# The first two expert layers leave PSUM through ScalarE and are weighted on GpSimd, with the steps of every engine placed anew

## The chip, the cores and the metric

One core of a Trainium2 chip. The metric is the time of one execution of the program on the device, in microseconds, as the median of several runs. The engines are TensorE (PE), VectorE (DVE), ScalarE (ACT), GpSimd (POOL) and SyncE (SP), which here only issues DMAs.

## What is computed

32 images of 16 x 16 pixels with 64 channels pass four residual stages, called a, b, c and d after the layer norms in front of them. The reference, cut to what matters:

```python
x = x + L0_conv(ln(x))      # state-space mixer: project, decay, state, mix, norm, project
t = t + L0_ffn(ln(t))       # mixture of 8 experts, hidden 128
x = x + L1_conv(ln(x))      # divisive normalisation: x / sqrt(3x3 pool of x*x + ...)
t = t + L1_ffn(ln(t))       # mixture of 8 experts, hidden 256

def ffn(xf):                # both, cut down
    w = weights of the two best of 8 gates, 0 for the other six
    for e in range(8):
        h = gelu(xf @ W1[e] + b1[e])
        out = out + w[:, e:e + 1] * (h @ W2[e] + b2[e])
```

Every expert is computed for every token; the gate weights make six of eight results zero.

## The kernel before

The images go in 8 groups g of 4 (1024 tokens). Per group there are two stages of small steps and two expert layers. `ab` is the mixer (centre_a ... mix_out) with the second norm and the first gate (centre_b ... send); `cd` is the pooling (centre_c ... turn_u) with the fourth norm and the second gate (centre_d ... send). The expert layers are written (l, g): (0, g) has 8 slots, one for each expert, (1, g) has 16. In the order of the program they are (0,0), (0,1), (0,2), (1,0), (0,3), (1,1), ..., (0,7), (1,5), (1,6), (1,7): until (0,2) the layers stand alone with gaps between, after it the program is a loop of 24 slots, in which the steps of `ab` and `cd` for later groups are strewn.

**What sets the order.** Every engine runs its own list of instructions, in order, and waits on semaphores. The list is made by `walk` (line 113): it goes through half slots, and at each emits the expert layers' work of that slot, then the final steps, then the steps of `ab` and `cd` whose place in the engine's table (`PE_AT`, `ACT_AT`, `DVE_AT`, `POOL_AT`, `SP_AT`, lines 58 to 81) falls on it. The tables' places are offsets against the start of the group's stage (`ab_start`, `cd_start`, with `AB_SHIFT` and `CD_SHIFT` for single groups). A place is no time: it only says what comes ahead of what on that engine.

**An expert layer.** In a slot TensorE makes the hidden values of one expert in PSUM (`hP`, 8 matmuls, L846), ScalarE takes Gelu into a ring `H` of 8 (L684), and four slots later TensorE multiplies by the second weights into `yP` (L865), two banks, one for each half of the tokens. A pair of experts is a unit j of 4, with two halves hf: 8 units u in a layer. VectorE evacuates a unit in one instruction (L1201): (yP + bias) * WB, into `ACC` for j = 0 and else into one of four buffers `YW`; GpSimd adds `YW` to `ACC` (L550, six times per layer). TensorE's next unit in the bank waits for `scaled`. `final` sums the two experts of each pair by a matmul with `fold` (two halves, on TensorE L698 into `sC`) and VectorE adds the residual (L1215).

**The gate's way.** TensorE `gate`, VectorE `top2` (14 small instructions), ScalarE one Exp, VectorE `weights` (4), TensorE `send` (a transposition, L726), ScalarE copies it (L594), then SP writes it to DRAM (w_scratch) and reads it back spread over the partitions as `WB` (8 DMAs, L440). `WB` is what L1201 multiplies by. Exp and Ln need another table of ScalarE than Gelu; a change of it is an ACT_TABLE_LOAD (L573 to the one, L684 back).

**GpSimd's list** has besides the additions: the variance of each norm (`sums_a` to `sums_d`, L489 and L492, a power that takes 1.65 us), the mixer's power (`y_sums`, L515), two residuals with offsets (`state` L511, `norm_c` L529), the scaling of the pooled norm (`scale`, L533), the low part of the first norm (`norm_a`, L497), and the stores.

## Time and profile before

| | us |
|---|---|
| median of 3 runs | 528.07 (527.76 to 529.21) |
| the profiled execution | 526.9, its span 525.1 |
| PE, DVE, ACT, POOL busy | 457.0, 400.9, 362.7, 250.5 |

The profile page says what each engine was busy with; the trace behind it can be asked for a stretch of time, a line, or the chain of waits that ended last. A row of the timeline is: start in us from the span's start, length in us, engine, line, operation, output <- inputs, form, number of instructions merged into the row, and in brackets how long the engine idled before it and what released it. A row of the chain is: start, length, what. A row that names x8 or x16 is that many instructions in one go. Matmuls are pipelined, so the start of the next row says more than the length of one.

### The profile page before, as it was taken

What the parts mean: (1) busy time and instruction counts of PE and PEld (TensorE: products, weight loads), DVE (VectorE), ACT (ScalarE), POOL (GpSimd) and SP (SyncE); (2) the same over time, 40 slices, a digit from 0 to 9 for tenths busy, and PEclk for the clock granted to TensorE, in tenths of its full rate; (3) what the DMA queues carried; (4) which work ended last, traced back from release to release, by engine and by line L of the source; (5) the groups of instructions that cost most, each with busy time, mean ns of one, the idle gap of its engine ahead of it and who ended that gap; (6) DMA issues with size and microseconds to landing.
All of it is one profiled execution on the core that took longest, in us unless ns stands there. A gap on an engine that the chain in (4) does not pass through costs nothing.

```text
span 525.1 us, 12027 instructions
## 1 busy us (share of the span) xinstructions
PE 457.0 (87%) x4722; PEld 234.3 (45%) x4722; DVE 400.9 (76%) x848; ACT 362.7 (69%) x445; POOL 250.5 (48%) x217
## 2 busy tenths in 40 slices
PE   0467958854999999999999999999998989999995
PEld 0454434432455445544554455445444444444342
DVE  6767487899699969997899878897988676675332
ACT  2236447534787978897789869886788677777751
POOL 3322364381474375736483457343835453624314
PEclk9999968975999999999999999999999999999999
DMA  7000801600580058203830174007600760330341
GB/s 263 1 22 4 181 1 39 147 2 1 132 198 18 1 123 184 63 2 83 198 69 21 33 189 107 22 3 165 162 21 1 165 161 22 85 81 1 91 93 41
DMA packets 17303, 41.99 MB, mean 80 GB/s; under 512 B 2656, under 2 KB 7904, under 8 KB 17120
## 3 DMA queue, kind: packets, MB, share of 16 engines
q1 hardware_dynamic: 16608, 39.13, 30.9%
q0 software_dynamic: 640, 2.10, 1.3%
q8 instruction: 38, 0.62, 0.5%
q14 instruction: 17, 0.14, 0.1%
HBM read 38.60 MB, written 2.62 MB: 78 GB/s over the span
## 4 chain that ended last, share of the span: by engine, by line
PE 44%; DVE 26%; ACT 14%; issue 8%; DMA 3%; POOL 3%; SPq 0%; POOLq 0%; DVEq 0%; ACTq 0%
PE hP L846 18%; PE yP L865 16%; ACT H L684 5%; PE sA L698 5%; ACT L684 3%; ACT L573 3%; PE sC L698 2%; DMA WB<-w_scratch 2%; DVE YW L1201 2%; DVE xcen L957 2%; DVE nacc L1157 1%; DMA w_scratch<-wTs 1%; DVE ACC L1201 1%; POOL stat_b L492 1%; ACT nacc L653 1%
## 5 line engine op out<-in xcount | busy, mean ns | idle before, releaser
L684 ACT ACTIVATE H<-hP,K 128x1024 f32<-128x1024 f32 x192 | 210.0, 1112 | 49.5 <-PE hP L846 48.9
L846 PE MATMUL hP<-xT,w 128*64 128x512 f16 x1536 | 203.8, 388 | 4.8 <-ACT H L684 4.7
L865 PE MATMUL yP<-H,w 128*64 128x512 f32 x768 | 197.6, 595 | 5.4 <-DVE YW L1201 4.4
L550 POOL TENSOR_TENSOR ACC<-ACC,YW 128x512 f32<-128x512 f32 x96 | 128.9, 1359 | 84.6 <-DVE YW L1201 84.6
L846 PEld LDWEIGHTS hP<-xT,w 128*64 128x64 f16 x1536 | 84.4, 112 | 125.3 <-issue 63.4
L1201 DVE SCALAR_TENSOR_TENSOR YW<-yP,K,WB 128x512 f32<-128x512 f32 x96 | 70.3, 744 | 24.0 <-PE yP L865 20.3
L865 PEld LDWEIGHTS yP<-H,w 128*64 128x64 f32 x768 | 50.4, 137 | 33.2 <-issue 10.9
L1201 DVE SCALAR_TENSOR_TENSOR ACC<-yP,K,WB 128x512 f32<-128x512 f32 x32 | 23.5, 747 | 33.1 <-DMA WB<-w_scratch 19.0
L1157 DVE SCALAR_TENSOR_TENSOR nacc<-PAD,K,nacc 128x528 f32<-128x528 f32 x56 | 44.9, 803 | 1.4
L515 POOL TENSOR_TENSOR stat_n<-stat_n,neg_half 128x8 f32<-128x8 f32 x8 | 13.2, 1647 | 56.5 <-DVE stat_n L1105 56.5
L573 ACT ACT_TABLE_LOAD x21 | 26.9, 1283 | 7.8 <-DVE nacc L1157 4.3
L698 PEld LDWEIGHTS sC<-fold,ACC 128*64 128x64 f32 x512 | 21.3, 147 | 21.9 <-issue 17.9
L684 ACT ACT_TABLE_LOAD x22 | 28.2, 1283 | 0.4
L698 PE MATMUL sC<-fold,ACC 128*64 128x64 f32 x512 | 22.2, 233 | 5.1 <-POOL ACC L550 3.5
L579 ACT ACTIVATE xsq<-xcen 128x512 f32<-128x512 f32 x24 | 15.1, 628 | 13.1 <-DVE xcen L957 13.1
L489 POOL TENSOR_SCALAR stat_c<-stat_c 128x8 f32<-128x8 f32 x8 | 1.6, 197 | 46.7 <-DVE stat_c L962 46.7
L619 ACT ACTIVATE ysq<-sA 128x512 f32<-128x512 f32 x15 | 9.0, 597 | 20.0 <-PE sA L698 19.5
L698 PE MATMUL sA<-win,xTa 128*64 128x152 f16 x236 | 14.0, 260 | 7.8 <-ACT proj L606 5.0
L1215 DVE TENSOR_TENSOR X<-sC,X 128x256 f32<-128x256 f32 x32 | 13.4, 418 | 9.4 <-PE sC L698 9.4
L497 POOL TENSOR_TENSOR xsplit<-xcen,xsplit 128x512 f16<-128x512 f32 x8 | 9.3, 1157 | 21.9 <-DVE xsplit L981 21.9
L583 ACT ACTIVATE xTa<-sA 128x1024 f16<-128x1024 f16 x8 | 8.1, 1019 | 16.2 <-PE sA L705 16.2
L533 POOL TENSOR_TENSOR zT<-nacc,xg 128x512 f32<-128x512 f32 x8 | 10.2, 1273 | 17.2 <-ACT nacc L655 17.2
(153 smaller groups left out, 621.1 us busy)
## 6 DMA issues: line engine op xcount, KB each, us to landing
WB<-w_scratch SPq DMA_DIRECT2D x128, 256.0 KB, 5.4
X<-in_x SPq DMA_DIRECT2D x8, 256.0 KB, 5.3
out<-X POOLq DMA_DIRECT2D x8, 256.0 KB, 2.8
WB<-in_m_W SPq DMA_DIRECT2D x1, 1024.0 KB, 9.2
WB<-in_m_W SPq DMA_DIRECT2D x1, 512.0 KB, 6.4
w<-in_m_W SPq DMA_DIRECT2D x1, 512.0 KB, 9.8
w_scratch<-wTs SPq DMA_DIRECT2D x16, 32.0 KB, 2.1
K<-in_consts SPq DMA_DIRECT2D x1, 453.5 KB, 7.0
```

Of the source, the lines that this page charges most:

```text
L515: pool.tensor_tensor(stat["n"][:, 3, :], stat["n"][:, 2, :], neg_half[:, :], ALU.pow)\
L550: pool.tensor_tensor(ACC[ACC_OF[m]][:, cols], ACC[ACC_OF[m]][:, cols], YW[:, u % 4, :], ALU.add).then_inc(summed, 1)
L573: act.preload_act_table_set(EXP_LN)
L579: nc.scalar.activation(d["q"][:, :, :], d["c"][:, :, :], ACT.Square).then_inc(ln_s[L].sem, 1)
L684: nc.scalar.activation(H[:, s % RING, :], hP[s % 2][:, :], ACT.Gelu, bias=b1[l][:, e * ch + c:e * ch + c + 1], scale=1.0 / WS)\
L698: mm = nc.tensor.matmul(ps[b * C:(b + 1) * C], weights[:, b * C:(b + 1) * C], rhs, start=start, stop=stop)
L846: mm = nc.tensor.matmul(hP[s % 2][b * C:(b + 1) * C, hf * HALF:(hf + 1) * HALF], w1[l][:, sp, w, b * C:(b + 1) * C], xT[l][g % 2][:, hf * ...
L865: mm = nc.tensor.matmul(yP[hf][a * C:(a + 1) * C, :], w2[l][:, (2 * j + a) * ch + c, :], H[:, (2 * ch * j + 2 * c + a) % RING, hf * HALF:( ...
L957: v.scalar_tensor_tensor(out=d["c"][:, :, :], in0=per_tile(st[:, 0, :], d["w"]), scalar=-1.0 / d["w"], in1=xin[:, :, :], op0=ALU.mult, op1 ...
L1157: v.scalar_tensor_tensor(out=nacc[:, 0:rows, :], in0=PAD[:, i:i + rows, j:j + SIDE], scalar=taps[:, 3 * i + j:3 * i + j + 1], in1=nacc[:, ...
L1201: v.scalar_tensor_tensor(out=dst, in0=yP[hf][:, :], scalar=b2[l][:, j:j + 1], in1=WB[l][:, j, cols], op0=ALU.add, op1=ALU.mult).then_inc(s ...
L1215: v.tensor_tensor(dst[g % 2][:, t4, :], ps, res[g % len(res)][:, t4, :], ALU.add).then_inc(fin, 1)
```

## The change

For the first two layers in the order (`POS[m] < LIFTED`, that is (0,0) and (0,1)) a unit leaves `yP` by a ScalarE instruction, Identity with the bias b2, into its `ACC` or `YW`, which counts `lifted`; TensorE's next unit in the bank waits for `lifted` in place of `scaled`. GpSimd waits for `lifted` and for `WB`, multiplies in place, counts `scaled`, and then adds as before. VectorE has no part in these 16 units. All tables of places are new, for all groups; so are three shifts: `AB_SHIFT` is 1 for groups 0 and 1, `CD_SHIFT` is 4 for group 0, -2 for 6 and -6 for 7.

```diff
--- before.py
+++ after.py
@@ -56,31 +56,31 @@
 DEPTH = 2
 NO_FINAL = (-1, -1, -1, -1)
 PE_AT = dict(
-    ab=dict(turn_a=3.5, proj0=4.5, proj1=5.5, proj2=7.5, state=17, mixer=19.5, y0=21.5, y1=22.5, y_sums=23.5,
-           mix_out=26, turn_b=35, gate=38.5, send=42.5),
-    cd=dict(turn_c=14.5, pool0=16, turn_u=23, turn_d=27.5, gate=28.5, send=31),
-    final=(14.5, 15.5, 24.5, 26.5))
+    ab=dict(turn_a=5.5, proj0=7.5, proj1=10.5, proj2=12.5, state=21.5, mixer=22, y0=23, y1=25, y_sums=26,
+           mix_out=27, turn_b=37.5, gate=39, send=42.5),
+    cd=dict(turn_c=15.5, pool0=16.5, turn_u=23.5, turn_d=29.5, gate=31, send=36.5),
+    final=(14, 16, 23, 26))
 ACT_AT = dict(
-    ab=dict(sums_a=-16, turn_a=2.5, proj0=4, proj1=5.5, proj2=7, decay=10.5, y0=20.5, y1=21.5, sums_b=27, turn_b=37,
-           top2=39.5, send=41.5),
-    cd=dict(sums_c=9.5, turn_c=14.5, norms=20.5, sums_d=23, turn_d=27, top2=29, send=31.5),
+    ab=dict(sums_a=-13, turn_a=5, proj0=9.5, proj1=10.5, proj2=12, decay=15.5, y0=23, y1=24, sums_b=29.5,
+           turn_b=36.5, top2=39.5, send=41.5),
+    cd=dict(sums_c=11, turn_c=15, norms=21.5, sums_d=24.5, turn_d=29.5, top2=33, send=35.5),
     final=NO_FINAL)
 DVE_AT = dict(
-    ab=dict(centre_a=-18, sums_a=-14.5, norm_a=-5.5, decay=8.5, values=13.5, state=17, mixer=20, y_sums=23.5,
-           mix_out=26.5, centre_b=27, sums_b=29.5, norm_b=32, top2=40, weights=41.5),
-    cd=dict(centre_c=8, sums_c=11, norm_c=12.5, pool0=17, pool1=18, pool2=18, pool3=19.5, turn_u=24, centre_d=24,
-           sums_d=24.5, norm_d=25, top2=28.5, weights=28.5),
-    final=(14, 14.5, 25, 27.5))
+    ab=dict(centre_a=-17, sums_a=-12, norm_a=-4.5, decay=14.5, values=19, state=20, mixer=22, y_sums=25, mix_out=28,
+           centre_b=28, sums_b=30, norm_b=34.5, top2=39, weights=40.5),
+    cd=dict(centre_c=9.5, sums_c=12, norm_c=13.5, pool0=17.5, pool1=18, pool2=19, pool3=19.5, turn_u=23.5,
+           centre_d=24, sums_d=24.5, norm_d=27, top2=32.5, weights=34.5),
+    final=(14, 15, 23.5, 25))
 POOL_AT = dict(
-    ab=dict(sums_a=-11, norm_a=-7.5, state=22.5, y_sums=22.5, sums_b=30),
-    cd=dict(sums_c=9, norm_c=13, scale=20, sums_d=24.5),
+    ab=dict(sums_a=-10, norm_a=-5.5, state=20.5, y_sums=25.5, sums_b=34),
+    cd=dict(sums_c=12.5, norm_c=19, scale=21, sums_d=25.5),
     final=NO_FINAL)
 SP_AT = dict(
-    ab=dict(decay=-18, send=29.5),
-    cd=dict(send=26.5, piece1=46.5, piece2=39, piece3=44.5),
+    ab=dict(decay=7.5, send=32.5),
+    cd=dict(send=28.5, piece1=44.5, piece2=29, piece3=44.5),
     final=NO_FINAL)
-STORE_AT = 34.5
-AB_LEAD = 40.5
+STORE_AT = 25.5
+AB_LEAD = 41
 
 
 def moe_start(layer, g):
@@ -91,8 +91,9 @@
     return moe_start(1, g - 1) + E * CHUNKS[1]
 
 
-AB_SHIFT = (0, 0, 0, 0, 0, 0, 0, 0)
-CD_SHIFT = (0, 0, 0, 0, 0, 0, 0.5, -2.5)
+LIFTED = 2
+AB_SHIFT = (1, 1, 0, 0, 0, 0, 0, 0)
+CD_SHIFT = (4, 0, 0, 0, 0, 0, -2, -6)
 CD_LEAD = 1
 
 
@@ -312,6 +313,7 @@
         gelu_done = sem("gelu_done")
         y_ready = sem("y_ready")
         scaled = sem("scaled")
+        lifted = sem("lifted")
         summed = sem("summed")
         ftr = sem("ftr")
         fin = sem("fin")
@@ -539,7 +541,16 @@
             def moe(m, s):
 
                 unit = y_unit(m, s - 2)
-                l = m[0]
+                l, g = m
+                if unit and POS[m] < LIFTED:
+                    j, hf, _ = unit
+                    u = 8 * POS[m] + 2 * j + hf
+                    cols = slice(hf * HALF, (hf + 1) * HALF)
+                    pool.wait_ge(lifted, u + 1)
+                    if hf == 0:
+                        pool.wait_ge(w_in[l][j], 32 * (g + 1))
+                    dst = ACC[ACC_OF[m]][:, cols] if j == 0 else YW[:, u % 4, :]
+                    pool.tensor_tensor(dst, dst, WB[l][:, j, cols], ALU.mult).then_inc(scaled, 1)
                 if unit and unit[0] >= 1 and unit[2] == CHUNKS[l] - 1:
                     j, hf, _ = unit
                     u = 8 * POS[m] + 2 * j + hf
@@ -670,6 +681,17 @@
             def moe(m, s):
                 l, g = m
                 ch = CHUNKS[l]
+                unit = y_unit(m, s - 1)
+                if unit and POS[m] < LIFTED:
+                    j, hf, _ = unit
+                    u = 8 * POS[m] + 2 * j + hf
+                    act.wait_ge(y_ready, u + 1)
+                    dst = ACC[ACC_OF[m]][:, hf * HALF:(hf + 1) * HALF] if j == 0 else YW[:, u % 4, :]
+                    if j == 0 and m in ACC_BEFORE:
+                        act.wait_ge(ftr, 2 * POS[ACC_BEFORE[m]] + hf + 1)
+                    if j > 0 and u >= 4:
+                        act.wait_ge(summed, sums_until(u - 4))
+                    nc.scalar.activation(dst, yP[hf][:, :], ACT.Identity, bias=b2[l][:, j:j + 1]).then_inc(lifted, 1)
                 if s < E * ch:
                     tables[0] = None
                     n = CHUNK_BASE[m] + s
@@ -859,7 +881,9 @@
                     if g == 0 and j == 0 and hf == 0 and c == 0:
                         pe.wait_ge(loaded[f"w2_{l}"], 16)
                     pe.wait_ge(gelu_done, CHUNK_BASE[m] + 2 * ch * j + 2 * c + 2)
-                    if c == 0 and u >= 2:
+                    if c == 0 and 2 <= u < 8 * LIFTED + 2:
+                        pe.wait_ge(lifted, u - 1)
+                    elif c == 0 and u >= 2:
                         pe.wait_ge(scaled, u - 1)
                     for a in range(2):
                         mm = nc.tensor.matmul(yP[hf][a * C:(a + 1) * C, :], w2[l][:, (2 * j + a) * ch + c, :],
@@ -1183,7 +1207,7 @@
 
                 unit = y_unit(m, s - 1)
                 l, g = m
-                if unit and unit[2] == CHUNKS[l] - 1:
+                if unit and unit[2] == CHUNKS[l] - 1 and POS[m] >= LIFTED:
                     j, hf, _ = unit
                     u = 8 * POS[m] + 2 * j + hf
                     cols = slice(hf * HALF, (hf + 1) * HALF)
```

## Rows read from the trace of the kernel before

**Rows 1.** Busy us by stretch: PE, PEld, DVE, ACT, POOL; granted clock, DMA share, GB/s.

```profile
44.00:80.00 36.00, 27.80 (x320) 15.66 (x318) 25.15 (x54) 19.18 (x26) 15.95 (x14) 0.86 0.30 67
80.00:127.00 47.00, 30.95 (x370) 17.52 (x369) 39.88 (x93) 23.84 (x37) 22.97 (x19) 0.79 0.23 52
...
216.00:271.00 55.00, 54.14 (x592) 27.18 (x590) 47.94 (x103) 45.39 (x57) 31.03 (x26) 1.00 0.38 89
...
381.00:480.00 99.00, 93.28 (x815) 44.79 (x813) 70.01 (x140) 76.01 (x83) 44.37 (x37) 1.00 0.29 71
```

**Rows 2.** The chain that ended last: shares over 60 to 142 us, and pieces.

```profile
by line: issue 11.7%; PE yP L865 5.6%; DVE YW L1201 5.4%; DMA WB<-w_scratch 5.0%; DVE xcen L957 4.9%; PE hP L846 4.7%; PE sA L698 3.9%; DVE nacc L1157 3.8%; DVE X L1116 3.1%; DVE Vs L1082 3.0%; DMA w_scratch<-wTs 2.5%; PE sC L698 2.4%; POOL
...
44.08 1.75 PE hP L846 x8
...
53.04 4.12 DMA WB<-w_scratch
...
89.51 4.08 DMA WB<-w_scratch
...
138.30 0.86 PE hP L846 x8
```

**Rows 3.** Timeline of TensorE, 10 to 136 us.

```profile
73.01 1.12 PE L698 MATMUL sC<-fold,ACC 128*64 128x64 f32 x16 [0.39 <-DVE X L1215]
...
80.11 1.93 PE L846 MATMUL hP<-xT,w 128*64 128x512 f16 x8
...
114.45 1.12 PE L698 MATMUL sC<-fold,ACC 128*64 128x64 f32 x16 [1.22 <-DVE X L1215]
117.06 1.07 PE L705 MATMUL sC<-ident,xsplit 128*64 128x128 f16 x16 [1.49 <-DVE X L1215]
...
127.21 1.93 PE L846 MATMUL hP<-xT,w 128*64 128x512 f16 x8
```

**Rows 4.** Timeline of GpSimd, 0 to 140 us.

```profile
61.27 1.65 POOL L515 TENSOR_TENSOR stat_n<-stat_n,neg_half 128x8 f32<-128x8 f32 x1 [8.40 <-DVE stat_n L1105]
62.89 5.40 POOL L550 TENSOR_TENSOR ACC<-ACC,YW 128x512 f32<-128x512 f32 x4
...
72.15 0.52 POOL L489 TENSOR_SCALAR stat_b<-stat_b 128x8 f32<-128x8 f32 x1
...
106.64 5.84 POOL L550 TENSOR_TENSOR ACC<-ACC,YW 128x512 f32<-128x512 f32 x4
```

**Rows 5.** Timeline of VectorE, 0 to 60 us.

```profile
16.53 0.22 DVE L1066 TENSOR_TENSOR zdt<-proj,K 128x64 f32<-128x64 f32 x1
...
17.31 0.69 DVE L962 TENSOR_REDUCE stat_a<-xsq 128x8 f32<-128x512 f32 x1 [0.30 <-ACT xsq L579]
...
18.55 1.22 DVE L1082 TENSOR_TENSOR Vs<-proj,zdt 128x1024 f32<-128x1024 f32 x1
```

**Rows 6.** Timeline of VectorE, 55 to 140 us.

```profile
108.47 0.74 DVE L1167 TENSOR_TENSOR X<-sC,X2b 128x256 f32<-128x256 f32 x2
...
119.27 0.22 DVE L1066 TENSOR_TENSOR zdt<-proj,K 128x64 f32<-128x64 f32 x1
...
133.93 0.76 DVE L973 TENSOR_TENSOR xnrm<-xcen,stat_c 128x256 f32<-128x256 f32 x2 [0.33 <-POOL stat_c L492]
```

**Rows 7.** Lines by source: duration in ns, least, median, most.

```profile
L550 POOL TENSOR_TENSOR ACC<-ACC,YW x96: 1257/1272/1833, 62.9 to 518.9; 128x512 f32<-128x512 f32 x96
...
L1201 DVE SCALAR_TENSOR_TENSOR YW<-yP,K,WB x96: 735/744/754, 59.5 to 518.1; 128x512 f32<-128x512 f32 x96
...
L620 ACT ACTIVATE yT<-sA x15: 592/592/593, 27.2 to 362.8; 128x512 f32<-128x512 f32 x15
...
L957 DVE SCALAR_TENSOR_TENSOR xcen<-stat_d,X x8: 692/1526/1532, 110.0 to 474.6; 128x512 f32<-128x512 f32 x8
```

**Rows 8.** The page's groups: busy us, mean ns; idle before, releaser.

```profile
L846 PE MATMUL hP<-xT,w 128*64 128x512 f16 x1536 | 203.8, 388 | 4.8 <-ACT H L684 4.7
...
L573 ACT ACT_TABLE_LOAD x21 | 26.9, 1283 | 7.8 <-DVE nacc L1157 4.3 <-DVE zdt L1069 3.2
```

## The prediction

> **What bounds the kernel now.** I read the busy time by stretch first. Between 216 and 271 us, one full period of the loop, TensorE is busy 54.14 of 55 us: there only TensorE's work counts, and the trace leaves 0.9 us per period to be won. In the two stretches before, which the change aims at, TensorE is busy 27.80 of 36 and 30.95 of 47 us, while VectorE has 39.88 of 47 [rows 1]. Then I read the chain that ended last over 60 to 142 us: the evacuations of the expert layers (DVE YW L1201) are 5.4% of these 82 us, or 4.4 us, and the landing of the spread gate weights is 5.0% [rows 2]. So the time is the prologue's length (until some 138 us), plus a loop full of TensorE work, plus a tail. A delay at the end of the prologue is paid in full, since TensorE has the same work left and no gaps to take it in.
>
> TensorE's order gives the marks. Layer (0,0) starts its first hidden matmuls at 44.08, (0,1) at 80.11 and (0,2) at 127.21 [rows 2, 3]; the sixth hidden slot of (0,2) starts at 138.30 [rows 2].
>
> **The change part by part.** The sum goes against the profiled execution, 526.9 us (span 525.1); the three runs have a median of 528.07, 1.2 us more, which I add at the end.
>
> *Taken off VectorE:* 16 evacuations of 0.744 us, 11.9 us [rows 7]. Of these at most the 4.4 us on the chain are time.
>
> *Added to ScalarE:* 16 copies with bias from PSUM. The like copy without bias takes 0.592 us [rows 7], so about 0.65 us (bounds 0.59 and, from the twice as wide Gelu, 1.11 us), 10.4 us in all. ScalarE has 19.18 busy of 36 and 23.84 of 47 us there [rows 1], and its Square and Copy already run between Gelus, so I put this at nothing, and no table load for Identity. Without that cover it would cost the 5 us per layer.
>
> *Added to GpSimd:* 16 in-place products of 128x512, of the shape of its additions: 1.272 us median, 1.257 at least, 1.833 at most [rows 7]; four back to back took 5.40 and 5.84 us [rows 4]. I take 1.30 each. Only GpSimd waits for the spread weights now, and per layer it then has 8 products and 6 additions, 14 x 1.30 = 18.2 us, where before VectorE evacuated beside its additions.
>
> *The start.* The sums of the second group now stand ahead of the first group's decay on VectorE, and their square ahead of the third copy of the projections on ScalarE. VectorE's decay started at 16.53, the sums at 17.31 (0.69 long), the scaled values at 18.55 [rows 5]. From decay to values took 2.0 us, of which ScalarE's square, ahead of the Exp, held up about 0.5. After: decay at 18.0, values 1.5 later at 19.5, **+1.0 us** (0.6 to 1.1), handed on to the layer's start, 45.1.
>
> *Layer (0,0).* The gates' weights land at 53.04 + 4.12 = 57.2 now [rows 2]. After: the step "weights" precedes "state" on VectorE, but the Exp and Ln of the next decay stand ahead of the first Gelu, and the third hidden slot, ahead of the weights' transposition on TensorE, waits for that Gelu. I take 58.0. TensorE no longer waits for this landing: its expert outputs are lifted as they come, and all are through by about 68. GpSimd: 58.0 + 18.2 + 1.7 for the mixer's power, which stands between the products (1.65) [rows 4] = 77.9. In its queue behind the last addition comes the variance of the next group's second norm, which started at 72.15 before [rows 4]; and on TensorE the two final steps, which need the additions, stand ahead of the second and third projections (the second final ran at 73.01) [rows 3]. Both paths lead to the start of (0,1): from that variance to it took 80.11 - 72.15 = 8.0 us; a table load of 1.28 us [rows 8] stood in this path ahead of the copy of the transposed norm and now comes after it, of which I count 0.9. 77.9 + 7.1 = 85.0: **+4.9**, the 1.0 included. The bounds: +3.5 with products of 1.257 and the start's 0.6, +7 with 1.46 (5.84/4) [rows 4].
>
> *Layer (0,1).* From its start to its weights took 13.5 us (80.11 to 89.51 + 4.08) [rows 2, 3]. On VectorE the values (1.22 us [rows 5]), a square sum and the state stood between the steps of this gate; they now come later, but the third slot of TensorE stands in front of the send: I take 0.9 off, 12.6, so 97.6. GpSimd is then still in the variance of the third norm (0.4 us), then 18.2 + 1.65 for the power + 0.8 until its input comes + 1.2 for the residual with its offset: 119.8 for the last addition. The second final ran at 114.45 [rows 3]. Behind it on GpSimd stands the scaling of the pooled norm (as long as an addition, 1.3), then TensorE's turn (0.9), 122.0. From VectorE's next step, 108.47, to TensorE's turn of the fourth norm, 117.06, took 8.6 us [rows 3, 6]. The same chain now has the second norm of group 2 between its steps, in the place of others, so I keep 8.6: 130.6, and 0.9 later (0,2) starts, 131.5 against 127.21: **+4.3**.
>
> *Behind it.* VectorE went from decay to the third norm's product, 119.27 to 135.4, almost without idling [rows 6]. After, the same list starts behind the fourth norm (about 130.4). The last gate's weights, a state and a square sum come later (0.69 for the sum, seven small steps of some 0.25, about 2.5 us [rows 5, 6]), but the 14 small steps of the fourth stage's gate stay in it, now behind the second gate. 130.4 + 16.1 - 2.5 = 144.0. TensorE's transposition of that norm stands ahead of the state and of the sixth slot, so this slot starts at about 145.3, not 138.30: +7.0, and the mixer's product and the fourth stage's send (1.1) are still owed: **+8.1**. If VectorE's early rest lets that list start sooner, 4 us of this stay, as in the step before.
>
> *The loop.* The Exp of both gates and of the decay now share one visit to the Exp table: 2 visits per period instead of 3, each with two loads of 1.28 us [rows 8]. ScalarE isn't the bound, but TensorE waited 4.7 us for Gelus in all [rows 8]; a quarter of that and something in the tail, **-1.1**. Bounds: -5 (all of the loop's gaps), +4 (below). The SP queue's pieces of weights, moved to just behind their send, wait for the previous group's products before the next image load can be issued; that load is needed a period later, nothing.
>
> Sum: 526.9 + 8.1 - 1.1 = 533.9; by the median of the runs 528.1 + 7.0 = **535.1 us**.
>
> **A rule that speaks against it.** VectorE's centring of the fourth stage takes 0.692 us at least and 1.526 at the median [rows 7]: it stretches beside GpSimd's additions. The Trainium skill, "SBUF — State Buffer", section "SBUF: two separate sides", says why: VectorE with two SBUF inputs and GpSimd hold one port pair by turns, the later one blocked for a whole instruction. The trace agrees with it here: 0.83 us more is less than one addition. By the rule the time would be that of the blocking rival below, by the trace's usual rows the sum above.
>
> **The rivals.** *VectorE's relief pays.* If GpSimd's longer queue stays hidden, the 4.4 us of evacuations on the chain go, the start costs 1.0, the loop stays: 528.1 - 3.4 = 524.7. For it: VectorE was 85% busy from 80 to 127 and TensorE idle 16 us [rows 1]. It decides where GpSimd's 14 steps end when its additions did, at 72.1: at (72.1 - 58.0 - 1.7)/14 = 0.89 us a step. Against it: the shortest in 96 is 1.257 [rows 7].
>
> *The two engines block each other.* With GpSimd at work without a gap, every VectorE step of the pooling and the norms with two inputs in SBUF stands against it. If all 28 steps took 1.46 in place of 1.30, 4.5 us more: 539.6. For it: the 5.84 us of four additions, beside the pooling [rows 4]. Against it: the evacuation that reads PSUM takes 0.744 throughout, so not every VectorE step collides.
>
> *The new places pay it back.* The loop's four periods lose all of their 0.9 us, and of the 5.7 us that TensorE idles from 381 to 480 [rows 1] more than half goes too: together -7, 528. Against it: the loop is TensorE's own work.
>
> *The loop gets a stall.* One gap of ScalarE for two gates, 1.3 us longer in three periods, adds 4; I hold this within the forecast's own range.
>
> That the lifting doesn't free TensorE from the weights is no case of its own: it waits for them only 0.8 us at (0,0).
>
> **How the numbers follow.** Forecast 0.55, relief 0.22, blocking 0.12, paid back 0.11. The forecast's own range is 530 to 540. The range to hold 8 in 10 reaches down half-way into the relief and over the blocking: 525 to 541. A measurement of this kernel tells 0.3%, 1.6 us, from nothing; faster is the relief and a little of "paid back", 0.23; the same 0.08; slower 0.69.
>
> **What would show it.** Right: (0,1) starts near 85, (0,2) near 131; GpSimd runs 14 steps without a break behind each landing of weights; TensorE idles at the final steps of (0,0) with ScalarE and VectorE idle too; VectorE's share from 44 to 80 falls by more than the 6 us. Wrong: the variance behind the last addition starts before 74, the sixth slot of (0,2) starts before 140, or the loop's period leaves 55 us by over 0.5.

## The result: 544.35 us after, 528 before

The changed kernel takes 544.35 us as the median of 4 runs (543.82 to 546.04), the kernel before beside it 527.91 (527.4 to 529.21): a ratio of 1.0316, 95% interval 1.0293 to 1.0339. The forecast was 535.1 with a range of 525 to 541; the sign was right, the size was not. The profiled execution's span grew from 525.1 to 542.5 us, by 17.4 where the sum had 7.0.

Busy time by stretch after, in the columns and stretches of [rows 1], with one stretch more:

```profile
44.00:80.00 36.00, 26.51 (x271) 13.33 (x272) 15.52 (x36) 20.47 (x29) 23.13 (x19) 0.92 0.29 68
80.00:127.00 47.00, 30.05 (x345) 16.93 (x345) 35.02 (x61) 28.00 (x41) 33.23 (x25) 0.79 0.23 52
127.00:142.00 15.00, 8.12 (x104) 5.50 (x104) 12.09 (x33) 7.33 (x12) 6.73 (x6) 0.59 0.01 2
216.00:271.00 55.00, 53.05 (x590) 28.40 (x588) 46.43 (x102) 42.43 (x53) 31.73 (x26) 1.00 0.36 84
381.00:480.00 99.00, 93.71 (x868) 44.85 (x866) 78.82 (x150) 73.49 (x83) 50.67 (x41) 1.00 0.37 87
```

From 44 to 80 us VectorE's busy time falls by 9.6 us and GpSimd's rises by 7.2, as meant. TensorE has 1.3 us less done there. And in the loop (216 to 271) TensorE is busy 53.05 us instead of 54.14: the loop lost time, where the forecast had it gain. From the first Gelu of (0,4) to that of (0,5) a period takes 55.6 us, 55.0 before.

TensorE's timeline, with the marks of [rows 3]: the two finals of (0,0), the start of (0,1), the two finals of (0,1), the start of (0,2), the send of its gate and its sixth hidden slot.

```profile
77.39 1.12 PE L720 MATMUL sC<-fold,ACC 128*64 128x64 f32 x16 [7.11 <-POOL ACC L561]
...
79.96 1.12 PE L720 MATMUL sC<-fold,ACC 128*64 128x64 f32 x16 [0.69 <-POOL ACC L561]
...
86.15 3.63 PE L868 MATMUL hP<-xT,w 128*64 128x512 f16 x16
...
120.90 1.12 PE L720 MATMUL sC<-fold,ACC 128*64 128x64 f32 x16 [6.69 <-POOL ACC L561]
...
125.45 1.12 PE L720 MATMUL sC<-fold,ACC 128*64 128x64 f32 x16 [2.67 <-POOL ACC L561]
...
137.35 1.95 PE L868 MATMUL hP<-xT,w 128*64 128x512 f16 x8
...
142.72 0.39 PE L748 MATMUL sA<-ident,wgt 128*64 128x128 f32 x1 [2.28 <-DVE wgt L1069]
...
150.21 1.05 PE L868 MATMUL hP<-xT,w 128*64 128x512 f16 x8
```

All four finals now wait for GpSimd (ACC L561), together 17.2 us. Before, the second ones waited for VectorE, 0.39 and 1.22 us [rows 3], and the first ones for GpSimd, but not for long:

```profile
70.99 1.12 PE L698 MATMUL sC<-fold,ACC 128*64 128x64 f32 x16 [0.18 <-POOL ACC L550]
...
110.96 0.98 PE L698 MATMUL sC<-fold,ACC 128*64 128x64 f32 x16 [1.67 <-POOL ACC L550]
```

(0,1) starts 6.04 us later than before, (0,2) 10.14, its sixth slot 11.91 (against the chain's 138.30; TensorE's timeline before has it at 138.13).

GpSimd's timeline in the second layer (L553 is the new product, L561 the addition), and VectorE's pooling taps (L1181) beside it; [rows 4] had four additions in 5.84 us:

```profile
102.57 1.27 POOL L553 TENSOR_TENSOR YW<-YW,WB 128x512 f32<-128x512 f32 x1
103.92 1.27 POOL L561 TENSOR_TENSOR ACC<-ACC,YW 128x512 f32<-128x512 f32 x1
...
110.63 1.72 POOL L553 TENSOR_TENSOR YW<-YW,WB 128x512 f32<-128x512 f32 x1
112.43 1.61 POOL L561 TENSOR_TENSOR ACC<-ACC,YW 128x512 f32<-128x512 f32 x1
114.00 1.71 POOL L553 TENSOR_TENSOR YW<-YW,WB 128x512 f32<-128x512 f32 x1
115.79 1.59 POOL L561 TENSOR_TENSOR ACC<-ACC,YW 128x512 f32<-128x512 f32 x1
117.34 1.72 POOL L553 TENSOR_TENSOR YW<-YW,WB 128x512 f32<-128x512 f32 x1
...
108.56 4.36 DVE L1181 SCALAR_TENSOR_TENSOR nacc<-PAD,K,nacc 128x528 f32<-128x528 f32 x3
...
116.18 6.65 DVE L1181 SCALAR_TENSOR_TENSOR nacc<-PAD,K,nacc 128x528 f32<-128x528 f32 x4
```

While VectorE idles (101.4 to 105.8) a GpSimd step takes 1.27 us. Beside the taps, and beside VectorE's residual and centring between them (112.8 to 116.2), it takes 1.59 to 1.72, and a tap takes 1.45 (4.36/3) to 1.66 (6.65/4). The medians over the kernel, 0.769 us for a tap, do not show it; the stretch does:

```profile
L561 POOL TENSOR_TENSOR ACC<-ACC,YW x96: 1253/1272/1732, 63.0 to 536.3; 128x512 f32<-128x512 f32 x96
L553 POOL TENSOR_TENSOR YW<-YW,WB x12: 1262/1274/1729, 61.6 to 122.2; 128x512 f32<-128x512 f32 x12
L694 ACT ACTIVATE YW<-yP,K x12: 687/695/778, 60.8 to 110.8; 128x512 f32<-128x512 f32 x12
...
L1181 DVE SCALAR_TENSOR_TENSOR nacc<-PAD,K,nacc x56: 752/769/1767, 108.6 to 478.1; 128x528 f32<-128x528 f32 x56
```

The page's groups that answer to [rows 8]: TensorE's wait for Gelus and ScalarE's table loads.

```profile
L868 PE MATMUL hP<-xT,w 128*64 128x512 f16 x1536 | 207.4, 393 | 12.7 <-ACT H L706 12.6
...
L584 ACT ACT_TABLE_LOAD x17 | 21.8, 1283 | 6.2 <-DVE nacc L1181 5.9
```

The loads became fewer (17 to the one table, 21 before), as forecast, and yet TensorE waited 12.6 us for Gelus instead of 4.7.

### The profile page after: what moved, and what is told of

Read it like the earlier page. It is cut to its first block, busy times and chain, and to the rows that moved or that the text cites. A ratio compares the mean times of both kernels' runs of the same rounds, so it can differ in the third digit from the quotient of the medians.

```text
span 542.5 us, 12041 instructions
## 1 busy us (share of the span) xinstructions
PE 458.6 (85%) x4722; PEld 238.8 (44%) x4722; DVE 396.3 (73%) x832; ACT 363.1 (67%) x453; POOL 278.8 (51%) x233
## 4 chain that ended last, share of the span: by engine, by line
PE 61%; DVE 13%; ACT 11%; POOL 8%; issue 7%; POOLq 0%; ACTq 0%; DVEq 0%
PE hP L868 24%; PE yP L889 22%; PE sA L720 6%; ACT H L706 4%; PE sC L720 4%; POOL YW L553 3%; POOL ACC L561 2%; ACT L706 2%; ACT L584 2%; PE sA L727 1%; POOL stat_n L517 1%; DVE xnrm L997 1%; PE sA L777 1%; PE sC L839 1%; PE sC L826 1%
## 5 line engine op out<-in xcount | busy, mean ns | idle before, releaser
L868 PE MATMUL hP<-xT,w 128*64 128x512 f16 x1536 | 207.4, 393 | 12.7 <-ACT H L706 12.6
L561 POOL TENSOR_TENSOR ACC<-ACC,YW 128x512 f32<-128x512 f32 x96 | 130.7, 1367 | 133.9 <-DVE YW L1225 132.8
L868 PEld LDWEIGHTS hP<-xT,w 128*64 128x64 f16 x1536 | 89.4, 113 | 141.4 <-issue 74.8
L1225 DVE SCALAR_TENSOR_TENSOR YW<-yP,K,WB 128x512 f32<-128x512 f32 x84 | 62.5, 745 | 26.2 <-PE yP L889 26.1
L1181 DVE SCALAR_TENSOR_TENSOR nacc<-PAD,K,nacc 128x528 f32<-128x528 f32 x56 | 54.0, 964 | 1.3
L1239 DVE TENSOR_TENSOR X<-sC,X 128x256 f32<-128x256 f32 x32 | 13.4, 420 | 28.0 <-PE sC L720 28.0
L1225 DVE SCALAR_TENSOR_TENSOR ACC<-yP,K,WB 128x512 f32<-128x512 f32 x28 | 20.8, 744 | 8.0 <-DMA WB<-w_scratch 6.4
L517 POOL TENSOR_TENSOR stat_n<-stat_n,neg_half 128x8 f32<-128x8 f32 x8 | 15.4, 1931 | 19.6 <-DVE stat_n L1129 19.5
L590 ACT ACTIVATE xsq<-xcen 128x512 f32<-128x512 f32 x24 | 15.1, 628 | 11.4 <-DVE xcen L981 11.3
L720 PE MATMUL sA<-win,xTa 128*64 128x152 f16 x236 | 14.7, 270 | 8.5 <-ACT proj L617 6.1
L720 PEld LDWEIGHTS sA<-win,xTa 128*64 128x64 f16 x236 | 11.6, 133 | 17.6 <-issue 7.6
L617 ACT ACTIVATE proj<-sA 128x456 f32<-128x456 f32 (+1 forms) x22 | 11.1, 507 | 11.0 <-PE sA L720 10.5
L727 PE MATMUL sA<-ident,xsplit 128*64 128x128 f16 x128 | 6.0, 245 | 14.7 <-POOL xsplit L499 11.2
```

Of the source, the lines that this page charges most:

```text
L517: pool.tensor_tensor(stat["n"][:, 3, :], stat["n"][:, 2, :], neg_half[:, :], ALU.pow)\
L561: pool.tensor_tensor(ACC[ACC_OF[m]][:, cols], ACC[ACC_OF[m]][:, cols], YW[:, u % 4, :], ALU.add).then_inc(summed, 1)
L590: nc.scalar.activation(d["q"][:, :, :], d["c"][:, :, :], ACT.Square).then_inc(ln_s[L].sem, 1)
L720: mm = nc.tensor.matmul(ps[b * C:(b + 1) * C], weights[:, b * C:(b + 1) * C], rhs, start=start, stop=stop)
L868: mm = nc.tensor.matmul(hP[s % 2][b * C:(b + 1) * C, hf * HALF:(hf + 1) * HALF], w1[l][:, sp, w, b * C:(b + 1) * C], xT[l][g % 2][:, hf * ...
L1181: v.scalar_tensor_tensor(out=nacc[:, 0:rows, :], in0=PAD[:, i:i + rows, j:j + SIDE], scalar=taps[:, 3 * i + j:3 * i + j + 1], in1=nacc[:, ...
```

## The experiments

A table first, since the runs are read together. The marks are differences to the kernel before in the start of a Gelu, read from ScalarE's timeline of one execution each; "last" is the eighth Gelu of (1,7). The landing of the first weights differs by 1.2 us between single executions (GpSimd's first product starts at 57.66 to 58.86 us in the six kernels that have the lift and the new order until there), so one mark says nothing finer than that. The time is the median, the ratio is against the kernel before, measured beside it.

| run | us | ratio (95%) | (0,1) first | (0,2) first | (0,2) eighth | last |
|---|---|---|---|---|---|---|
| the change | 544.35 | 1.0316 (1.0293–1.0339) | +6.0 | +10.2 | +13.4 | +17.4 |
| places_only | 541.12 | 1.0242 (1.0226–1.0259) | +1.4 | +7.8 | +10.9 | +14.7 |
| lift_only | 543.02 | 1.0284 (1.0267–1.0301) | +6.8 | +15.1 | +15.0 | +15.8 |
| lift_first_layer_only | 546.14 | 1.0339 (1.0319–1.036) | +6.0 | +10.4 | +13.6 | +19.2 |
| quarter_products | 540.62 | 1.0235 (1.021–1.026) | +2.3 | +4.9 | +8.1 | +13.6 |
| old_places_quarter | 531.00 | 1.0066 (1.0044–1.0087) | +1.7 | +3.7 | +3.7 | +4.9 |
| shift0_places | 535.95 | 1.0153 (1.0128–1.0179) | +0.2 | -1.0 | +2.7 | +8.2 |
| shift0_lifted | 545.23 | 1.0333 (1.0305–1.036) | +4.9 | +8.4 | +12.1 | +17.6 |
| old_until_loop | 532.57 | 1.0087 (1.0062–1.0113) | -0.2 | 0.0 | 0.0 | +5.0 |
| change_until_loop | 542.29 | 1.0268 (1.0242–1.0294) | +4.9 | +9.0 | +12.2 | +14.8 |
| taps_read_psum | 541.55 | 1.0253 (1.0225–1.0282) | +6.1 | +7.1 | +10.3 | +14.3 |
| first_unit_lifted | 528.94 | 1.0013 (0.9997–1.0029) | -0.8 | +0.3 | +0.3 | +1.7 |
| one_unit_first_layer | 527.46 | 0.9993 (0.9981–1.0004) | -0.8 | -0.5 | -0.5 | -0.1 |

**Which half costs it?** The first four runs take the change apart. Theory Q: the lift's longer GpSimd queue makes most of the loss. Rival P: the new places make it.

```diff
places_only:            -LIFTED = 2
                        +LIFTED = 0
lift_first_layer_only:  +LIFTED = 1
lift_only:              all tables, AB_SHIFT, CD_SHIFT, AB_LEAD and STORE_AT as before, LIFTED = 2
quarter_products:       -pool.tensor_tensor(dst, dst, WB[l][:, j, cols], ALU.mult)
                        +part = slice(hf * HALF, hf * HALF + 128)
                        +pool.tensor_tensor(dst, dst, WB[l][:, j, part], ALU.mult)   # dst 128 wide too
```

> All places and shifts of the changed kernel, no layer lifted (the evacuation on VectorE for all 16 layers). Theory Q (the lift's GpSimd queue makes most of the 16.4 us, the places cost the loop and the tail about 4 and the start 1): 533 us, (0,2)'s first Gelu within 3 us of the kernel before (130.3), the first Gelus of (0,3) to (0,6) 54.9 + 0.7 us apart. Rival P (the places alone cost it, the lift is neutral): 541 us or more, (0,2)'s first Gelu at 138 or later.

> The two lifted layers in the places and shifts of the kernel before. Theory Q: GpSimd again does 14 steps behind each landing, (0,2)'s first Gelu is 8 to 11 us later than before (138 to 141), the loop keeps its 55.0 us: 537 to 540 us. Rival P: 528, (0,2) no more than 2 us later.

> The changed kernel with only (0,0) lifted. Theory Q: (0,1)'s first Gelu stays at 89.0, but from (0,1) to (0,2) VectorE evacuates again and the blocked GpSimd steps go: 4 to 6 us of the 16.4 come back, 538.5 to 540.5 us. Rival P: 544, no change.

> The changed kernel with GpSimd's 16 products on 128 of 512 columns; three quarters of each unit stay unweighted in (0,0) and (0,1). All waits and all instructions stay. If the time is GpSimd's queue (Q), each product falls from 1.27 to about 0.45 us, each layer's queue by 6.5 us or more, (0,1) starts 5 to 6 us sooner and (0,2) 10 to 12 us sooner: 533 to 535 us. If it is the order of the final steps and the waits rather than the steps' length (rival P), the time stays within 2 us of 544.

Neither theory holds. places_only came out by P, lift_only lies above both (Q ended at 540), lift_first_layer_only gave nothing back (546.14, even 1.8 above the change), and quarter_products lies between the two (Q ended at 535, P began at 542). Each half alone costs nearly the whole, 12.9 and 14.8 us over the 528.26 of the kernel before beside them, and both together cost 16.4. So the two delays lie over one another. The marks show where: with the lift alone all of it is there at (0,2) and the loop adds almost nothing; with the places alone (0,1) is 1.4 us late, and the loss comes between (0,1) and (0,2) and again in the loop. In places_only TensorE's second final of (0,1) waits for VectorE:

```profile
121.47 1.12 PE L720 MATMUL sC<-fold,ACC 128*64 128x64 f32 x16 [5.31 <-DVE X L1239]
```

and VectorE's timeline of that run shows what it was busy with, the last four taps ahead of the first final's addition (L1239), for which the second final waits:

```profile
116.44 4.05 DVE L1181 SCALAR_TENSOR_TENSOR nacc<-PAD,K,nacc 128x528 f32<-128x528 f32 x4
120.41 0.68 DVE L986 TENSOR_REDUCE stat_b<-xsq_b 128x8 f32<-128x512 f32 x1
121.00 0.42 DVE L1239 TENSOR_TENSOR X<-sC,X 128x256 f32<-128x256 f32 x1
```

So a new theory, R: the shift of group 0's stage `cd` by four slots puts its pooling, its fourth norm and its gate between (0,1) and (0,2). That chain is late by itself, and a GpSimd queue that is late too only lies beside it.

**The queue and the shift, each by itself; and the loop.**

```diff
old_places_quarter: lift_only, with the 128-wide products of quarter_products
shift0_places:      -CD_SHIFT = (4, 0, 0, 0, 0, 0, -2, -6)
                    +CD_SHIFT = (0, 0, 0, 0, 0, 0, -2, -6)
                    +LIFTED = 0
shift0_lifted:      the same shift, LIFTED = 2
old_until_loop:     LIFTED = 0; each engine's list in the old order up to the slot in which (1,0)
                    begins, then what is left of it in the new order
```

> The lift of both layers with the old places and shifts, but GpSimd's 16 products work on 128 of 512 columns (three quarters of each product are left out). Theory Q2: in the old places the lift's whole cost (543.0 against 528.3) is the length of GpSimd's queue behind the landing of the spread weights: 8 products of 0.54 us instead of 1.35 leave 6.5 us per layer, more than the 6.8 us that (0,1) was late, so the time goes back to 528 to 531 and (0,1) starts within 0.7 us of 82.9 (its first Gelu). Rival E2: the evacuation through ScalarE or the changed wait of TensorE's bank is what costs there: 536 to 543, and (0,1) stays over 4 us late.

> The changed places without the lift (evacuation by VectorE as before), and the first group's shift of the stage cd set back from 4 to 0, so that its pooling, fourth norm and gate stand four slots earlier. places_only gave 541.1. Theory R: the delay before (0,2) comes from that shift (the fourth norm of group 0 and the second final stand between (0,1) and (0,2), the second norm of group 2 behind them): without it only the start (1.4 us) and the loop (about 3.7 us) stay, 532 to 535. Rival N: the other new orders (the final's additions behind the pooling, the values and the state later) make the delay: 539 to 542.

> The changed kernel with that one shift set back from 4 to 0, the lift kept. Theory R with the queue: the shift was chosen around GpSimd's longer queue; without it the fourth stage's steps stand ahead of the queue's end on VectorE and TensorE, and the delay of (0,1) by the queue stays: 541 to 546, no better than the change. Rival: the shift alone was the harm, and the lift adds only its own few us: 534 to 538.

> No lift; the old order of every engine up to the slot in which (1,0) begins, the new order from there on, so the prologue is that of before and the loop that of the change. Theory L: the loop of the new places loses by itself what the marks of places_only lose behind (0,2), 3.7 us: 530.5 to 533.5. Rival M: the loop loses only where it is entered late, with the fourth stage's send still owed: 527 to 529.5. Should the new loop gain, as my forecast had it: 527.

By their times three of the four came out by the first theory; shift0_places lies 0.95 us above its range, 3 below the rival's. old_places_quarter has (0,1) 1.7 us late, where its theory allowed 0.7. In the old places the lift costs 14.8 us with whole products and 3.4 with quarter ones, so there it is mostly the length of GpSimd's queue that costs; at most 3.4 us are left for ScalarE's 16 lifts, TensorE's changed wait and what the quarter products still take. Taking the shift back saves 5.2 us of the places alone (541.12 to 535.95) and nothing with the lift (544.35 and 545.23): the queue covers the shift's delay. The new loop by itself costs 4.9 us (532.57 against 527.65). If these simply add, which was not shown, the places alone are 4.9 of the loop, 5.2 of the shift and some 2.8 that no run takes apart.

**Do VectorE and GpSimd hold each other up?** The taps have both large inputs in SBUF. Taking one from PSUM leaves VectorE the same number of instructions.

```diff
-scalar=taps[...], in1=nacc[:, 0:rows, :], ...
+scalar=taps[...], in1=sC[:, :] if g == 0 else nacc[:, 0:rows, :], ...   # 512 of 528 columns for g == 0
+TensorE's next use of sC waits for all nine taps of group 0
```

> The changed kernel, but the first group's seven long pooling taps on VectorE take their second input from PSUM (the projection beside them) instead of the running sum in SBUF, so the running sum is left out there; each tap still writes 128x512. Theory B (VectorE with two SBUF inputs and GpSimd block each other): GpSimd's steps between 109 and 124 us go back from 1.59 to 1.73 us to about 1.35, the taps from 1.46 to 1.66 us to some 0.75, the second layer's last addition comes about 3 us sooner (122.5 instead of 125.4), and the time is 540.5 to 542. Rival: the steps are long for another reason (the reading of PSUM counts as much, or ScalarE's lifts are what they meet): durations stay and the time stays at 544, within 1.

It came out by theory B. GpSimd's timeline over the same additions and products, and the taps, of this run:

```profile
109.97 1.27 POOL L553 TENSOR_TENSOR YW<-YW,WB 128x512 f32<-128x512 f32 x1
...
114.75 1.26 POOL L561 TENSOR_TENSOR ACC<-ACC,YW 128x512 f32<-128x512 f32 x1
115.97 1.27 POOL L553 TENSOR_TENSOR YW<-YW,WB 128x512 f32<-128x512 f32 x1
117.32 1.26 POOL L561 TENSOR_TENSOR ACC<-ACC,YW 128x512 f32<-128x512 f32 x1
...
120.94 1.26 POOL L561 TENSOR_TENSOR ACC<-ACC,YW 128x512 f32<-128x512 f32 x1
...
108.23 2.31 DVE L1183 SCALAR_TENSOR_TENSOR nacc<-PAD,K,sC 128x512 f32<-128x512 f32 x3
...
113.47 3.08 DVE L1183 SCALAR_TENSOR_TENSOR nacc<-PAD,K,sC 128x512 f32<-128x512 f32 x4
```

A tap takes 0.77 us (3.08/4) instead of 1.66, a GpSimd step 1.27 again, the last addition ends at 122.2 instead of 125.3, and 2.8 us of time are gone. The two steps that stayed long (1.68 and 1.71 from 111.3 on) lie beside VectorE's residual and centring, which read two SBUF inputs.

**Does a short lift pay?** VectorE's relief was a rival of the forecast. Here only the first pair of experts (j = 0) is lifted, in the old places, so that GpSimd has two more steps in a layer and not eight.

```diff
first_unit_lifted:    ScalarE and GpSimd as in the change `if unit and unit[0] == 0 and POS[m] < LIFTED`
                      VectorE evacuates `if ... (POS[m] >= LIFTED or unit[0] > 0)`; tables as before
one_unit_first_layer: the same with LIFTED = 1
```

> The kernel before with its old places; of the first two layers only the first pair of experts (j = 0, two of eight units) leaves PSUM through ScalarE and is weighted by GpSimd, all other units by VectorE as before. GpSimd's list grows by 2 products of 1.27 us instead of 8, and it waits for the landing anyway. Theory G (a short lift pays): TensorE no longer waits for the landing and VectorE is rid of 3 us: 525.5 to 527.5. Theory Q2 (any step in GpSimd's list ahead of the additions is paid at the last addition): VectorE evacuates at 0.74 us and GpSimd adds at 1.35, so GpSimd's end moves by the two products: +1 to +3 per layer, 529.5 to 533.

> The old places; only the first pair of experts of layer (0,0) is lifted by ScalarE and weighted by GpSimd, all else as before. In first_unit_lifted (0,1) started 0.8 us earlier than before, and the second layer's lift gave it back (0.3 late at (0,2), 1 us from there on). Theory G2: the gain at (0,1) is kept: 527.0 to 527.7 when before is 528.0. Rival: it is taken back before (0,2) by the weights' landing of (0,1), which another chain sets: within 0.3 of before.

Neither beats the kernel before by what can be measured: 1.0013 (0.9997 to 1.0029), between both expectations, and 0.9993 (0.9981 to 1.0004). The second gains 0.8 us at (0,1), of which 0.5 is left at (0,2). Both marks are of single executions and within what one mark can tell. With two of the eight units lifted no more of VectorE's relief was seen; what all eight would bring without GpSimd's longer queue was not run.

**Do prologue and loop add up?**

```diff
change_until_loop: LIFTED = 2; the new order up to the slot in which (1,0) begins, then the old order
```

> The changed kernel with the lift and the new order up to the slot in which (1,0) begins, and the old order of before from there on. If prologue and loop add up, the loop's 4.9 us (old_until_loop against before) come off the 544.4: 538.5 to 540.5. If the old loop only starts later and pays its owed steps in another place, or the late prologue had covered the loop's stalls: 542 to 545.

Only in part: 542.29, by the second expectation, 2.1 us off the change and not 4.9. With the old order behind it the mark stays at +14.4 from (1,0) to the tail; with the new one it is +14.1 at the first Gelu of (1,0), falls to +12.4 at the eighth, and then rises to +17.4.

**What stalls the loop?** In old_until_loop TensorE's two large waits in a period are these, and they come again in each period:

```profile
233.70 1.05 PE L915 MATMUL hP<-xT,w 128*64 128x512 f16 x8 [0.46 <-ACT H L753]
240.54 1.05 PE L915 MATMUL hP<-xT,w 128*64 128x512 f16 x8 [1.20 <-ACT H L753]
```

ScalarE's timeline of the run ahead of them:

```profile
231.62 1.02 ACT L641 ACTIVATE xT<-sA 128x1024 f16<-128x1024 f16 x1 [1.93 <-PE sA L774]
232.54 3.37 ACT L753 ACTIVATE H<-hP,K 128x1024 f32<-128x1024 f32 x3
235.93 1.28 ACT L631 ACT_TABLE_LOAD   x1
...
238.08 1.28 ACT L753 ACT_TABLE_LOAD   x1
239.37 2.12 ACT L753 ACTIVATE H<-hP,K 128x1024 f32<-128x1024 f32 x2
```

ScalarE stands 1.93 us at the copy of a transposition that TensorE has yet to make (turn_b), and soon after it is away from Gelu for 3.44 us (235.93 to 239.37), the merged visit to the other table. The gap by itself is hardly longer than the longest before, 3.29 us:

```profile
226.11 1.28 ACT L573 ACT_TABLE_LOAD   x1
...
229.40 2.12 ACT L684 ACTIVATE H<-hP,K 128x1024 f32<-128x1024 f32 x2
```

Five runs follow; in the three with "visits" in their names the Exp of the gates and the Exp and Ln of the decay are copies in the loop, so the gates and the decay are left out there.

```diff
loop_turn_b_later:     old_until_loop, ScalarE's table in the loop: -turn_b=36.5  +turn_b=37.5
loop_no_gate_visits:   loop_turn_b_later, in the loop: -ACT.Exp, ACT.Ln  +ACT.Copy, and no table load for them
before_no_gate_visits: the kernel before with the same
no_visits_send_later:  loop_no_gate_visits, both gates' send one slot later on TensorE and ScalarE
turn_b_send_later:     loop_turn_b_later with the same later send
```

> As old_until_loop (old order up to (1,0), new order behind it, no lift; 532.6), with one place changed in the new order: ScalarE's copy of the second norm's transposition (turn_b) goes from 36.5 to 37.5, one Gelu later. Theory S: in the new order ScalarE stands 1.93 us at this step, since TensorE makes the transposition only after that slot; the Gelus behind it come late and TensorE waits 0.46 and then, behind the merged visit to the Exp table, 1.20 us in each period. With the step later the first wait goes and the second halves: 529.5 to 531. Rival V: the merged visit alone makes the stall (3.4 us without a Gelu): 532 to 533, the 1.2 us stay.

> As loop_turn_b_later (530.7), but in the loop the Exp of both gates and the Exp and Ln of the decay are plain copies, which need no other table, so the merged visit with its two table loads is left out (the gates and the decay are wrong there). Theory V2: the 1.20 us that TensorE waits for a Gelu behind that visit in each period is the rest of the new loop's loss; it goes, and the time comes within 1 us of before_no_gate_visits: 525 to 526.5. Rival F: the final steps and the shifts of the last groups (TensorE's 1.6 us at the second final) are the rest: 2 us or more above before_no_gate_visits.

> The kernel before with the same left out: from the same groups on, the Exp of both gates and the Exp and Ln of the decay are plain copies, and their two visits per period with four table loads go. Before, TensorE waits 0.21 and 0.19 us behind them in a period, so both theories expect 1.5 to 3 us less than before: 525 to 526.5.

> As loop_no_gate_visits (528.85; the Exp of gates and decay left out in the loop), with both gates' transpositions (send) one slot later on TensorE and ScalarE. In loop_no_gate_visits TensorE idled 0.84 + 0.62 us per period at these two, for VectorE's weights of the two gates, which the new order makes in one go. Theory W: with the visit gone that wait was the loop's next bound; a slot later it goes, 1.46 us in five periods: 522.5 to 525, near before_no_gate_visits (523.97). Rival: the later send brings a late landing of the weights, and TensorE waits for its bank instead: 527 to 529.

> As loop_turn_b_later (530.7, nothing left out), with the same two transpositions one slot later. Theory W2: there TensorE waits 1.20 us per period for the Gelu behind the merged visit, ahead of the send, so the place of the send changes nothing: 530 to 531.5. Rival: the Gelu's lateness comes from ScalarE's copies of the transposed weights, which now come a slot later: 527.5 to 529.5.

loop_turn_b_later gave 530.69 (1.0053, 1.0036 to 1.0071): the 0.46 us are gone, and some 2 of the 4.9 us with them (1.9 between the two medians, 2.3 against the kernel before beside each). The time is theory S's, but the 1.20 us stayed whole, as the rival had it, where S had them halve:

```profile
239.66 1.05 PE L915 MATMUL hP<-xT,w 128*64 128x512 f16 x8 [1.20 <-ACT H L753]
```

But the visit isn't the rest, and theory V2 falls. loop_no_gate_visits gave 528.85 (1.0019, 1.0009 to 1.003), before_no_gate_visits 523.97 (0.992, 0.9906 to 0.9935), 1.0 below what was expected: without the visits the two orders are 4.9 us apart, where rival F had 2 or more. In the periods of loop_no_gate_visits TensorE has no such wait for a Gelu. It now waits a little later, at the two gates' transpositions, for VectorE's weights:

```profile
239.71 0.27 PE L797 MATMUL sC<-ident,wgt 128*64 128x128 f32 x1 [0.85 <-DVE wgt L1118]
240.59 0.27 PE L797 MATMUL sA<-ident,wgt 128*64 128x128 f32 x1 [0.62 <-DVE wgt L1118]
```

With the send a slot later (no_visits_send_later: 533.07, 1.0106, 1.0074 to 1.0139) that wait is gone too, and TensorE waits for its bank, which VectorE evacuates:

```profile
243.48 1.08 PE L938 MATMUL yP<-H,w 128*64 128x512 f32 x4 [1.48 <-DVE YW L1274]
```

So theory W falls as well, and its rival, a wait at the bank for late weights, has the time wrong. What makes this run 4.2 us slower than loop_no_gate_visits is not the period: 4.4 us come between the eighth Gelu of (1,7) and its last (+5.06 to +9.45), where VectorE's first evacuation stands for the landing of the last group's weights and TensorE behind it:

```profile
507.88 0.75 DVE L1274 SCALAR_TENSOR_TENSOR ACC<-yP,K,WB 128x512 f32<-128x512 f32 x1 [9.34 <-DMA WB<-w_scratch]
...
508.77 1.08 PE L938 MATMUL yP<-H,w 128*64 128x512 f32 x4 [2.48 <-DVE ACC L1274]
```

turn_b_send_later gave 538.11 (1.0193, 1.0176 to 1.021), outside both of its expectations. From (0,4) to (0,7) its marks are those of loop_turn_b_later within 0.3 us; it loses its time behind that, 4.6 us of it in the same place (+5.16 to +9.74).

In loop_turn_b_later, loop_no_gate_visits and no_visits_send_later TensorE idles 1.2 to 1.5 us per period in the same 5 us, behind ScalarE, VectorE's weights or VectorE's evacuation. What these have in common in the new order is that both gates' small steps (28, then 8) stand close together on VectorE; that this is the cause was not shown. Nor do these waits make the rest of the loss: from (0,4) to (0,6) each of the three kernels loses only 0.2 to 0.3 us a period against the kernel before. The rest of loop_turn_b_later's loss, 2.6 us by the medians, comes behind (0,6), from +0.55 to +4.05, in the last layers, where the shifts of groups 6 and 7 are new too. Rival F named them; no run takes these shifts back, so which step costs it stays open.

## Why the prediction was wrong

Its signs: (0,1) and (0,2) later, the 14 steps, TensorE idle at the finals, and VectorE's relief in the first stretch, came, and so did the start's +1.0 (TensorE's first hidden matmuls at 44.93 us, 43.90 before); (0,2) near 131 did not, it was 137.35. Of the signs of being wrong one came, the loop's period, 55.6 us. Its steps against the marks, in us of the profiled execution:

| step | forecast | measured | missed by |
|---|---|---|---|
| landing of the weights of (0,0) | 58.0 | 58.50 | 0.5 |
| 14 steps and the power behind it | 19.9 | 21.4 (58.50 to 79.90) | 1.5 |
| from there to (0,1) | 7.1 | 6.25 (to 86.15) | -0.85 |
| (0,1) to its landing | 12.6 | 13.7 (to 99.82) | 1.1 |
| landing to the last addition's end | 22.2 | 25.5 (to 125.3) | 3.3 |
| from there to (0,2) | 11.7 | 12.05 (to 137.35) | 0.35 |
| (0,2) to its sixth slot | 13.8 | 12.9 (to 150.21) | -0.9 |
| still owed there | 1.1 | 1.5 (to the eighth Gelu's +13.4) | 0.4 |
| the loop and the tail | -1.1 | +4.0 (+13.4 to +17.4) | 5.1 |

The misses add up to 10.4, which is 17.4 less 7.0.

**The loop was the larger failure**, 5.1 of the 10.4 us, and its sign was wrong. The step counted table loads (fewer, and they were) as if TensorE's waits for Gelus went with them. old_until_loop showed the new order losing 4.9 us behind the prologue of before. Behind the change's own prologue it costs only 2.1 (change_until_loop), so part of the +4.0 is owed by the late prologue. By the marks 1.1 of it come until (0,6) and 2.9 behind it (+14.5 to +17.4): what the forecast called "something in the tail" and counted as a gain. The price that it named for a gap of ScalarE 1.3 us longer, +4, was set aside within the range, and the gap is not what grew (3.44 us against 3.29); the step ahead of the gap, a copy that ScalarE now reaches before TensorE has made its input, was not looked for at all, and cost some 2 us in old_until_loop. What was to be won by the visits was there: taking them out of the kernel before saves 3.8 us (527.79 to 523.97).

**The GpSimd steps were mis-sized**, 4.8 us. The forecast took 1.30 us for each of 28. Measured, the 14 of (0,0) took 1.41 (21.4 less the power's 1.65; 1.35 without two waits for ScalarE's lifts, 0.60 and 0.22 us, which the forecast put at nothing), those of (0,1) 1.53 (25.5 less the power, the offset residual's 1.5 and 0.9 of idling). The prediction had the row that said so, 5.84 for four [rows 4], and the rule beside it, and kept the step of an engine whose neighbour mostly reads PSUM, when the change gives both engines long runs of SBUF work at once. The rival that the engines block each other had the steps nearly right, 1.46 each, and taps_read_psum shows the mechanism in the second layer, worth 2.8 us of time; its 539.6 was short because it kept the loop's -1.1.

**What was right for less than its reason.** "Behind it" held nearly (12.9 for 13.8, 1.5 owed for 1.1). But the sum took the new places for the frame in which GpSimd's queue sets the time. The runs show a second chain of the same length beside it: with the lift gone, places_only keeps +7.8 of the +10.2 at (0,2), by the shift of group 0's stage (-1.0 with the shift taken back). The forecast mentions that shift nowhere as a price. Its lower bound at (0,1), +3.5, comes to +3.9 from the terms that it names; nothing hangs on it.

**The rivals.** VectorE's relief needed 0.89 us a step; with the two steps per layer that leave GpSimd's queue nearly as it was, it brought 0.8 us at (0,1), less than one mark can tell, and in time nothing that can be told from the kernel before. That the places pay the lift back fell with lift_only and places_only: both lose.

## What to carry to other kernels

Price a step that is moved to another engine by how it runs beside that engine's new neighbours, from the row where both are at work, not by its median over the kernel; and ask of each engine that is given a longer queue which instruction stands behind its last step. When a change has two halves, run each half: two late chains that lie beside each other hide one another's cost, and undoing one of them alone gives little back. A wait that is taken from an in-order list is worth something only if the next step in line was ready; in this packed loop it was so for one wait (0.46 us) and not for the two others.

## What the hardware showed

A tap and a GpSimd step beside each other, both at work without a break, come out even: 1.66 us each (6.65/4, and 1.59 to 1.72), less than the 0.77 and 1.27 that they take alone would give one after the other (2.04). The Trainium skill, "SBUF — State Buffer", section "SBUF: two separate sides", says that VectorE with two SBUF inputs and GpSimd hold the shared ports by turns, each for a whole instruction. The trace agrees that two SBUF inputs are what collides (with one from PSUM the taps took 0.77 and the steps beside them 1.27), but not that each holds the other off for a whole instruction: some 0.4 us of each pair still ran side by side. Here the measurement decides.

The lift itself, an Identity with bias from PSUM, took 0.695 us at the median, 0.1 more than the copy without bias of [rows 7], and needed no table load.
